# Attention lead of a fused cross-attention and mixture kernel: order of the small copies in the DMA queue, and earlier slots for four rope tiles

### What is the reference?

```python
def attention(q, k, v, q_norm_w, k_norm_w, w_out):      # q = layernorm(x), k = v = ctx_512
    q, k = rms_norm(q, q_norm_w), rms_norm(k, k_norm_w) # B=4, T=512, C=512, 16 heads, 4 KV heads, hd=32
    q, k = q * cos + rotate_half(q) * sin, k * cos + rotate_half(k) * sin
    scores = where(causal, einsum('bgnqd,bgkd->bgnqk', qg, k) / sqrt(hd), -1e30)
    return einsum('bgnqk,bgkd->bgnqd', softmax(scores), v) @ w_out.T

def ffn(x):                                             # x = layernorm(x)
    probs = softmax(xt @ w_router); topk_p, topk_idx = top_k(probs, 4)
    basis = silu(xt @ w_gate) * (xt @ w_up)             # 8 units of 256
    out = sum over the 4 chosen of coeff * (mix[topk_idx] . basis) @ w_down
    return out + silu(xt @ shared_w_gate) * (xt @ shared_w_up) @ shared_w_down

x = x + attention(layernorm(x), ctx_512, ctx_512, ...)
x = x + ffn(layernorm(x))
```

### What was edited?

Only numbers in the slot tables of the first batch change. In the queue, the fourth entry of tile 4's copies moves from slot 7 to slot 13, which is behind the two stores of the keys (slot 12); the six loads of the keys, all in slot 13 before, are split into three at slot 14 and three at slot 17; the fourth entry of tile 6's copies moves from slot 16 to slot 18. The ropes of tiles 6 to 9 start at slots 8, 13, 19 and 24 (before: 9, 16, 23, 27). With them the query scale of the second half (three small GpSimd operations) moves from slot 9 to 7, and the moments of the fourth row block of x from slot 7 to 5 on VectorE. No operation is added or removed.

```diff
 FIRST_TILES = dict(
-    rope=(-34, -32, -20, -12, -7, 6, 9, 16, 23, 27), turn=(-17, -13, -8, -1, 6, 12, 15, 21, 27, 34),
-    stack=((), (), (), (), (7,) * 4, (13,) * 2, (16,) * 4, (22,) * 4, (28,) * 4, (35,) * 4))
+    rope=(-34, -32, -20, -12, -7, 6, 8, 13, 19, 24), turn=(-17, -13, -8, -1, 6, 12, 15, 21, 27, 34),
+    stack=((), (), (), (), (7, 7, 7, 13), (14, 17), (16, 16, 16, 18), (22,) * 4, (28,) * 4, (35,) * 4))
...
-PREP = dict(key_squares=(-39, 4, -29, -10), key_scale=(-36, 5, -26, -7), query_scale=(-35, 9, -23, -6))
+PREP = dict(key_squares=(-39, 4, -29, -10), key_scale=(-36, 5, -26, -7), query_scale=(-35, 7, -23, -6))
...
-MOMENTS = (-39, -38, 4, 7, -32, -27, -13, -9)
+MOMENTS = (-39, -38, 4, 5, -32, -27, -13, -9)
```

### What did one profiled run look like?

One profiled execution on the slowest core, in us unless ns is written; L12 is line 12 of the kernel. 1 busy time (PEld: TensorE's weight loads), 2 busy tenths in 40 slices (PEclk: granted clock), 3 DMA queues, 4 the chain that ended last, 5 costly groups with the idle time before them and its releaser, 6 DMA issues. The chain is left out here.

```text
span 828.9 us, 15292 instructions
## 1 busy us (share of the span) xinstructions
PE 769.7 (93%) x4180; PEld 610.2 (74%) x4180; DVE 654.1 (79%) x1635; ACT 577.7 (70%) x1413; POOL 530.1 (64%) x685
## 2 busy tenths in 40 slices
PE   2668799999999999999999999999999999999998
PEld 2545577777777778777778788777887887788876
DVE  7656787879788788788888797788778887688774
ACT  3867887778778667687788686687786775654542
POOL 4546679775687859785577958876465615662561
PEclk9967999999999999999999999999999999999999
DMA  8322144454445445644545435554445435444550
GB/s 291 115 68 73 38 133 167 146 185 133 158 158 173 150 154 191 220 143 151 177 167 176 128 130 175 172 177 142 158 158 174 149 122 189 162 164 142 206 186 26
DMA packets 57052, 127.03 MB, mean 153 GB/s; under 512 B 10920, under 2 KB 28040, under 8 KB 56968
## 3 DMA queue, kind: packets, MB, share of 16 engines
q1 hardware_dynamic: 56968, 126.04, 45.7%
HBM read 107.55 MB, written 4.46 MB: 135 GB/s over the span
## 5 line engine op out<-in xcount | busy, mean ns | idle before, releaser
L1607 PE MATMUL u<-w_h,t_h 128*128 128x512 f32 x640 | 259.1, 405 | 5.4 <-POOL w_l L889 2.5
L1607 PE MATMUL u<-w_h,t_l 128*128 128x512 f32 x640 | 250.4, 391 | 0.0
L1607 PE MATMUL u<-w_l,t_h 128*128 128x512 f32 x640 | 250.4, 391 | 0.0
L1260 DVE TENSOR_TENSOR w_l<-w_raw,w_h 128x512 fp32r<-128x512 f32 x288 | 249.1, 892 | 0.3 <-ACT w_h L931 0.3
L931 ACT ACTIVATE w_h<-w_raw 128x512 fp32r<-128x512 f32 x384 | 218.9, 620 | 9.4 <-DMA w_raw<-in_w_units 9.2
L889 POOL TENSOR_TENSOR w_l<-w_raw,w_h 128x512 fp32r<-128x512 f32 x96 | 139.4, 1452 | 89.6 <-ACT w_h L931 89.6
L965 ACT ACTIVATE scores<-scores,mx 128x384 f32<-128x384 f32 (+1 forms) x224 | 128.5, 574 | 73.0 <-DVE mx L1203 72.1
L897 POOL TENSOR_TENSOR macc<-macc,gb 128x256 f32<-128x256 f32 x112 | 106.5, 954 | 69.5 <-DVE gb L1363 69.1
L1607 PEld LDWEIGHTS u<-w_h,t_h 128*128 128x128 f32 x640 | 120.6, 188 | 33.6 <-issue 7.2
L1203 DVE CUSTOM_DVE_ANT_0 scores<-s,mask_qk 128x384 f32<-128x384 f32 (+1 forms) x224 | 112.3, 503 | 39.5 <-PE s L1483 39.0
L1607 PEld LDWEIGHTS u<-w_h,t_l 128*128 128x128 f32 x640 | 120.2, 188 | 26.9
(11 more groups left out here) (150 smaller groups left out, 1195.5 us busy)
## 6 DMA issues: line engine op xcount, KB each, us to landing
w_raw<-in_w_units SPq DMA_DIRECT2D x160, 512.0 KB, 4.2
w_raw<-in_w_out_t SPq DMA_DIRECT2D x16, 512.0 KB, 4.5
w_raw<-in_shared_w_down SPq DMA_DIRECT2D x16, 512.0 KB, 4.5
q_st<-turned_h SPq DMA_DIRECT2D x232, 32.0 KB, 2.7
out<-x SPq DMA_DIRECT2D x16, 256.0 KB, 2.1
q_st<-turned_l SPq DMA_DIRECT2D x116, 32.0 KB, 2.6
x<-in_x SPq DMA_DIRECT2D x3, 1024.0 KB, 9.3
k_st<-turned_h SPq DMA_DIRECT2D x48, 32.0 KB, 2.7
```

What stands on the lines that cost most here:

```text
L1260: e.tensor_tensor(w_l[:, i % WR, k, :], w_raw[:, i % WR, k, :], f32(w_h[:, i % WR, k, :]), ALU.subtract).then_inc(s_wl, 1)
L1607: last = e.matmul(u_bank[n % 2][:], t[:, k, cols], ww[:, i % WR, k, :], start=(k == 0 and m == 0), stop=(k == KC - 1 and m == 2))
```

### How fast was the old version?

| | us |
|---|---|
| time, median of 3 runs | 831.18 (831.11 to 832.22) |
| the profiled execution's own time | 830.64 |
| its span in the trace | 828.9 |
| TensorE matmul busy in the span | 769.7 (93%) |
| VectorE busy | 654.1 (79%) |
| ScalarE busy | 577.7 (70%) |
| GpSimd busy | 530.1 (64%) |

### What happened to the run time?

The edit hardly moved the run time (-0.37%).

| | before | after |
|---|---|---|
| time, median of 6 runs each, on one chip | 831.27 (829.83 to 832.26) | 828.58 (827.89 to 829.77) |
| ratio, 95% interval | | 0.9963 (0.9953 to 0.9974) |
| the profiled execution's own time | 830.64 | 827.89 |
| its span | 828.9 | 826.2 |
| TensorE matmul busy | 769.7 | 771.4 |

The kernel is 0.37% (2.7 to 3.1 us) faster: that is clear of the noise, inside the forecast range, and near the forecast of 828.3 us. The busy sums of all engines stay within 2 us, so what went is idle time.

What follows compares the result with a forecast made beforehand. The prediction took TensorE's waits in the lead as the bound, the longest 3.56 us for tile 6's first copies. It summed 2.2 + 1.0 = 3.2 us, expecting 2.9 us at the end: 828.3 us, range 825.0 to 831.5.

Steps and rivals of the forecast that it cites:

- a microsecond won in the lead reaches the end: Past the lead TensorE is busy in nine tenths of every slice, so time won in the lead should reach the end.
- the reordered copies win 2.2 us at the first score of the fifth span: In SyncE's queue, tile 6's copies start near 45.9 instead of 48.77; first score about 50.0 instead of 52.19, 2.2 us won.
- the counter-cost: ScalarE's high part of tile 6 waits for tile 4's last copy, about 1.5 us later; TensorE's work pushed back about 1.3 us.
- GpSimd's later `rrep` copy costs TensorE 2 us near 37, absorbed by 42: Tile 6's earlier rope goes mostly ahead of the rrep copy; TensorE idles some 2 us, absorbed by idle time before 42.2.
- the earlier ropes give about 1 us: At tile 8, the sooner rope removes the 0.89 us GpSimd wait and part of the 1.29 us behind it: about 1 us.
- the clock would add something, counted as nothing: A higher granted clock after a shorter gap would come on top; nothing was counted for it.
- The terms of 2.2 and 1.0 us: 2.2 us from the copies at the fifth span's first score, 1.0 us from tile 8's sooner rope; sum 3.2 us.

### Why the total was right and its terms were not

**Main cause.** The kernel is 0.37% faster (0.9963, 0.9953 to 0.9974) because the rope of the ninth tile (tile 8, the queries of the seventh span) starts four slots sooner. Before, GpSimd idled 7.06 us for ScalarE's `o_h` (the high part of the attention output) and then ran an unbroken chain from 57.60 to 70.25 us that held this rope (4.0 us), the next tile's rope, two scales, a small copy and two operations for the low part `o_l`, and TensorE's first projection matmul started at 70.31, as that chain ended. TensorE also waited 0.89 us for this rope itself at 62.34. Program order had put the rope behind the first `o_l`, which waited for `o_h`. Moved in front of it, it fills idle time. With this one number changed the kernel before took 0.9977 of its time (0.9966 to 0.9989), and the whole change without it 1.0001 (0.9986 to 1.0017): enough for most of the gain, and the rest of the change gained nothing measurable without it.

**That a microsecond won in the lead reaches the end: right from the dense products on, wrong within the lead.** The first projection matmul came 2.25 us sooner, TensorE's turn of the spread inverse sums (`rrep`) near 75 us 2.55 us, and the end 2.7 us. But of the 0.65 us won at 52 us only 0.22 were left at 60.

**That the reordered copies win 2.2 us at the first score of the fifth span, and bring them to the end: wrong, the step that failed.** That score came 0.65 us sooner, 0.22 us were left at 60 us, and the new order of copies alone measured 0.9994 (0.9980 to 1.0009). Two things went wrong in it. First, the counter-cost was mis-sized. The stores did go 1.56 us sooner, as I had put it. I had also seen that ScalarE's high part of the seventh tile waits for the fifth tile's last copy, which the change moves behind two stores, but priced the delay at 1.5 us. It was 2.6 us (43.48 to 46.06): the copy was issued 1.66 us later (43.16 instead of 41.50) and took 2.8 us to land instead of 1.9. TensorE's last turned probabilities ahead of the span slipped from 47.87 to 50.44, 2.6 us where I had put 1.3. The Trainium skill, "TensorE: Matmul & The Clock Gate", section "Architectural detail: the array is 16× 32×32, not 1× 128×128", says that ScalarE and VectorE take their instructions strictly first in, first out. The trace agrees: ScalarE stood idle 2.39 us at that copy, and the exponential behind it, whose maxima VectorE had ready at 43.20, started only at 46.34. Second, I took the first score for the place that passes a gain on. What passes it on is ScalarE's `o_h` near 57 us, which starts GpSimd's chain. With the new order alone the score came 0.9 us sooner, but the delay of ScalarE had also put an earlier `o_h` 2.3 us back (47.32 instead of 45.03), and with it GpSimd's rope of the eighth tile, for which TensorE then waited 0.78 us. The next `o_h` came at 56.99, before at 57.10, and the first projection at 70.20, before at 70.31. In the whole change, where that rope is earlier, TensorE waited 0.90 us for VectorE's maxima at 53.82 instead.

**What ate the queue's gain: the wait for that buffer, shown for the order alone.** With memory of its own for the seventh tile's parts, the new order with all ropes in their old slots measured 0.9975 (0.9961 to 0.9990): GpSimd's chain took 12.6 us as before but started about 2 us sooner, counted from the same place in the lead. With the same memory in the whole change the score came at 49.33 instead of 51.54, but the time did not fall further (0.9973, 0.9961 to 0.9985): the copies of the maxima, ready at 60.86, left the queue at 63.72, and TensorE waited 3.20 us for them. So the queue's gain and the rope's gain don't add. All copies go through SyncE's one queue, where each takes about 0.6 us, so what stands behind in program order is late by their sum.

**That GpSimd's later `rrep` copy costs TensorE 2 us near 37, absorbed by 42: right.** TensorE waited 1.72 us at 39.31, and turned the seventh tile at 41.72, against 42.22 before.

**That the earlier ropes give about 1 us: right place, too small.** They alone measured 0.9966 (0.9953 to 0.9979), some 2.8 us. I counted the 0.89 us wait at the ninth tile's turn and part of the wait behind it, but not that the same 4.0 us rope also delayed the `o_l` that the projection needs. Up to the turn of the row maxima (64.25 before, 62.71 after) the change won 1.54 us, from there to the first projection 0.71 us more. With the rope still in GpSimd's chain, which ended at 70.25, TensorE could not have kept these.

**That the clock would add something, counted as nothing: about 0.8 us in this pair of executions.** In both, the granted clock fell from 2.4 to 1.2 GHz near 64 us (mean 0.77 from 63.5 to 64.0 before, 0.76 from 64.0 to 64.5 after); from 60 to 64 us TensorE was busy for 1.56 us (before) and 2.55 us (after). The change had moved three score matmuls ahead of that point. The first line is the kernel before, the second the kernel after:

```profile
64.49 1.67 PE L1483 MATMUL s<-k_st,q_st 96*128 96x512 f32 x3
...
62.92 1.27 PE L1483 MATMUL s<-k_st,q_st 96*128 96x512 f32 x3
```

From the turn of the maxima to the end of the product with the values behind it TensorE had no wait in either and took 3.28 us before and 2.76 us after. That is 0.52 of the 0.71 us. The clock came back some 3 to 4 us into the dense products, and these began 2.25 us sooner. Here is one stretch (its length, TensorE's busy time and matmuls, granted clock, DMA share, GB/s), first of the kernel before:

```profile
71.00:74.00 3.00, 3.00 (x9) 0.50 0.21 55
```

and then of the kernel after:

```profile
71.00:74.00 3.00, 3.00 (x15) 0.99 0.21 55
```

That gave 0.3 us more, from 2.25 to 2.55 us. How much of it belongs to the change and how much to the execution is open. With the ninth tile's rope alone the second part was 0.7 us (1.82 to 2.50). With all four ropes and the old order of copies it went the other way: from the first projection to the `rrep` turn TensorE took 5.52 us, in the kernel before 5.02.

The terms of 2.2 and 1.0 us thus erred in opposite directions, the copies' far too high and the ropes' too low, and 828.3 against 828.58 us measured is no confirmation of either. Whether the ropes other than the ninth tile's add anything to it is also open: 0.9966 with all and 0.9977 with the one have intervals that overlap.

### What carries over to other kernels?

Ahead of a stretch that an engine fills, look at every engine's chain into its first product and at the input that starts the chain, not at the longest wait of the bottleneck engine. Here that product moved when the chain lost 4.0 us of work (1.9 us won) and when it started 2 us sooner (2.1 us won). Easing a wait of 3.6 us ahead of it, without moving the chain's start, won nothing measurable. Work without a late input should stand in program order in front of an instruction that waits several microseconds. Before a copy is moved back in a queue, ask who reuses its source buffer, and give that tile memory of its own if the engine that reuses it is needed for other work.

### What did the runs show of the hardware?

Small copies within SBUF (32 KB each) left SyncE's queue one after another every 0.6 us, whether or not their data were long ready, so twelve of them held up everything behind by 8 us; the copies of the maxima (4 KB each) took the same time, 1.29 us for two. A copy's time from issue to landing depended on where it stood: the fifth tile's last copy took 1.9 us in the kernel before, and 2.8 us in all five kernels that put it behind the two stores to DRAM; whether the stores are the reason was not tested. And executions of one kernel differed by 1.4 to 7 us: with the change but for the ninth tile's rope, twelve runs spread from 829.03 to 836.04 us, and the profiled one, the slowest, had a mean granted clock of 0.973 where the kernel before had 0.981. What makes the spread is open; 0.979 went with 829.03 us as well as with 831.26 us.
